# Self- and cross-attention of a decoder layer in one program: queries turned by DMA, the layer norm moved between engines

## What was changed

Both attention stages are put into one block, and the cross-attention part of each engine's program starts as soon as that engine's self-attention part is issued, with waits on semaphores of self-attention where memory is reused or data is read. The first bias rows are loaded during the last batch of self-attention. The query tile and `stack` (now padded to 128 columns a head) are transposed by DMA from SBUF to SBUF on the SyncE queue, in place of TensorE and ScalarE, and the pipeline before the logits is one or two quarters longer. In the layer norm, VectorE gives the row sum with the residual sum, ScalarE the sum of squares and the normalised tile, GpSimd three operations on one column; before, VectorE took the statistics and GpSimd normalised the tile. The running maximum of the output is kept in four columns and merged once a unit. SyncE's program is unrolled instead of looped.

```diff
+                if isinstance(b, int) and b == BATCH - 1:
+                    pool.dma_start(b_rows[:, j], bias_rows[:, j * P:(j + 1) * P, :].rearrange("h p k -> p h k")).then_inc(
+                        rows_in[j], 16)
...
+            def turn_heads(s, b, t):
+                if not inside(4 * s + b, t):
+                    return
+                tile = 4 * (4 * s + b) + t
+                sp.wait_ge(q16_ready, tile + 1)
+                if tile >= 2:
+                    sp.wait_ge(mx_done, 8 * (tile - 1))
+                sp.dma_start_transpose(q_heads[:, t % 2].rearrange("p (c r) -> p c r", r=P),
+                                       q16[:, t % 2]).then_inc(qT_in[t % 2], 16)
+
+            def turn_stack(s, b, t):
+                n = 4 * s + b
+                if not inside(n, t):
+                    return
+                tile = 4 * n + t
+                sp.wait_ge(mx_ready, 8 * (tile + 1))
+                sp.wait_ge(high_ready, tile + 1)
+                sp.wait_ge(low_ready, tile + 1)
+                if n >= 2:
+                    sp.wait_ge(lg_done, 20 * (n - 1))
+                sp.dma_start_transpose(qs[:, n % 2, :, t * P:(t + 1) * P],
+                                       stack[:, t % 2].rearrange("p h d -> p (h d)")).then_inc(st_in[t % 2], 16)
+
             def load_x1(s, b, t):
                 if not inside(4 * s + b, t):
                     return
                 tile = 4 * (4 * s + b) + t
+                sp.wait_ge(done.x1_out[s % 2], 16 * (2 * b + s // 2 + 1))
                 if not (isinstance(s, int) and tile < 2):
...
-            sp.dma_start(ident_f[:], identity).then_inc(consts_in, 16)
+            sp.wait_ge(done.proj_done, done.jobs)
+            sp.wait_ge(done.rope_ready, 2 * done.blocks)
+            sp.dma_start(comb[:, 0, 0], identity).then_inc(consts_in, 16)
             load_x1(0, 0, 0)
+            sp.wait_ge(done.kb_out, 16 * BLOCKS)
             load_kb(0, 0)
             load_x1(0, 0, 1)
+            sp.wait_ge(done.ks_out, 16 * BLOCKS)
             load_ks(0, 0)
-            load_kb(1, 1)
...
+                n = 4 * s + b
+                if 4 * n + i == -7:
+                    sp.wait_ge(ident_ready, 2)
+                if 4 * n + i == -4:
+                    for j in range(2):
+                        sp.wait_ge(done.x1_out[j], 16 * done.blocks // 2)
+                    sp.wait_ge(done.ks_out, 16 * done.blocks)
+                    sp.wait_ge(done.kb_out, 16 * done.blocks)
+                    load_bias(0, 0)
+                    load_v(0, 0)
+                if 4 * n + i == -3:
+                    load_bias(0, 1)
+                    load_kb(1, 1)
+                turn_heads(*span_at(s, b, i, 6))
+                turn_stack(*span_at(s, b, i, 4))
+                if 4 * n + i >= -5:
+                    load_x1(*span_at(s, b, i, 7))
+                if n < 0:
+                    return
...
-            over_spans(sp, quarter)
+            for q in range(-8, QUARTERS + 9):
+                quarter(q // 16, q // 4 % 4, q % 4)
...
+                e = t % 2
+                pool.wait_ge(sq_ready, tile + 1)
+                pool.tensor_tensor(vare[:, e:e + 1], ssq[:, e:e + 1], eps[:], ALU.add).then_inc(vare_ready, 1)
                 pool.wait_ge(vare_ready, tile + 1)
-                pool.tensor_tensor(rstd[:, t % 2:t % 2 + 1], vare[:, t % 2:t % 2 + 1], minus_half[:],
-                                   ALU.pow).then_inc(rstd_ready, 1)
-
-            def finish(s, b, t):
+                if not (isinstance(tile, int) and tile < 2):
+                    pool.wait_ge(x2_ready, tile - 1)
+                pool.tensor_tensor(rstd[:, e:e + 1], vare[:, e:e + 1], minus_half[:], ALU.pow).then_inc(rstd_ready, 1)
+                pool.wait_ge(rstd_ready, tile + 1)
+                pool.tensor_tensor(nshift[:, e:e + 1], nmean[:, e, 0:1], rstd[:, e:e + 1],
+                                   ALU.mult).then_inc(nshift_ready, 1)
+
+            def store(s, b, t):
...
-                pool.wait_ge(rstd_ready, tile + 1)
-                if not (isinstance(tile, int) and tile < 2):
-                    pool.wait_ge(x2_out[e], 16 * (2 * (4 * s + b) + t // 2))
-                    pool.wait_ge(amax_part, tile - 1)
-                pool.tensor_tensor(spacer[:], minus_half[:], minus_half[:], ALU.mult)
-                pool.tensor_scalar(x2t[:, e], y[:, e], mv[:, e, 0:1], rstd[:, e:e + 1],
-                                   ALU.subtract, ALU.mult).then_inc(x2_ready, 1)
...
-                low_half(*span_at(s, b, i, 4))
                 combined_low(*span_at(s, b, i, -2))
+                store(*span_at(s, b, i, -8))
                 reciprocal_root(*span_at(s, b, i, -7))
-                finish(*span_at(s, b, i, -7))
+                low_half(*span_at(s, b, i, 6))
...
-            def copy_heads(nu, t):
-                if not inside(nu, t):
-                    return
-                tile = 4 * nu + t
-                act.wait_ge(qT_done, tile + 1)
-                if not (isinstance(tile, int) and tile < 2):
-                    act.wait_ge(mx_done, 8 * (tile - 1))
-                act.activation(q_heads[:, t % 2], ps_t16[:, 0:DIM], ACT.Copy).then_inc(qT_ready, 1)
-
-            def copy_stack(nu, t, eu, half):
-                if not inside(nu, t):
-                    return
-                tile = 4 * nu + t
-                act.wait_ge(st_done, 2 * tile + half + 1)
-                if not (isinstance(nu, int) and nu < 2):
-                    act.wait_ge(lg_done, 20 * (nu - 1))
-                act.activation(qs[:, eu, 8 * half:8 * half + 8, t * P:(t + 1) * P],
-                               ps_t16[0:STACK, :].rearrange("p (h t) -> p h t", t=P), ACT.Copy).then_inc(st_ready, 1)
 
             def weights(n, g, k):
...
+            def squares(nu, t):
...
+                act.wait_ge(mean_ready, tile + 1)
...
+                act.activation(sq_out[:], y[:, s], ACT.Square, bias=nmean[:, s, 1:2], scale=float(DIM) ** -0.5,
+                               accum_out=ssq[:, s:s + 1]).then_inc(sq_ready, 1)
+
+            def finish(nu, t):
+                if not inside(nu, t):
...
+                act.wait_ge(nshift_ready, tile + 1)
+                if not (isinstance(tile, int) and tile < 2):
+                    act.wait_ge(x2_out[s], 16 * (2 * nu + t // 2))
+                    act.wait_ge(amax_part, tile - 1)
+                act.activation(x2t[:, s], y[:, s], ACT.Identity, bias=nshift[:, s:s + 1],
+                               scale=rstd[:, s:s + 1]).then_inc(x2_ready, 1)
+
             def quarter(n, i, e):
                 copy_combined(*at(n, i, -3), (e + (i - 3) // 4) % 2)
                 weights(n, i, 0)
                 weights(n, i, 1)
-                copy_stack(*at(n, i, 3), (e + (i + 3) // 4) % 2, 1)
+                squares(*at(n, i, -7))
                 weights(n, i, 2)
                 combined_high(*at(n, i, -2))
                 weights(n, i, 3)
-                token_half(*at(n, i, 5))
-                copy_stack(n + 1, i, 1 - e, 0)
+                finish(*at(n, i, -7))
+                stack_halves(*at(n, i, 6))
                 weights(n, i, 4)
-                copy_heads(*at(n, i, 5))
-                stack_halves(*at(n, i, 5))
+                token_half(*at(n, i, 7))
 
             over_quarters(act, quarter)
...
                 dve.scalar_tensor_tensor(out=y[:, s], in0=ps_w[:], scalar=1.0 / WSCALE, in1=xres[:, s],
-                                         op0=ALU.mult, op1=ALU.add).then_inc(y_ready, 1)
+                                         op0=ALU.mult, op1=ALU.add, accum_out=ysum[:, s:s + 1]).then_inc(y_ready, 1)
                 dve.wait_ge(y_ready, tile + 1)
-                dve.bn_stats(bn[:, s], y[:, s]).then_inc(bn_ready, 1)
-                dve.wait_ge(bn_ready, tile + 1)
-                dve.memset(bn_spacer[:], 0.0)
-                dve.bn_aggr(mv[:, s], bn[:, s]).then_inc(mv_ready, 1)
-                dve.wait_ge(mv_ready, tile + 1)
                 if not (isinstance(tile, int) and tile < 2):
-                    dve.wait_ge(rstd_ready, tile - 1)
-                dve.tensor_scalar(vare[:, s:s + 1], mv[:, s, 1:2], EPS, None, ALU.add).then_inc(vare_ready, 1)
+                    dve.wait_ge(nshift_ready, tile - 1)
+                dve.tensor_tensor(nmean[:, s], ysum[:, s:s + 1].to_broadcast([P, 2]), mean_scale[:], ALU.mult).then_inc(mean_ready, 1)
 
...
-                dve.tensor_reduce(amax_t[:, t % 2:t % 2 + 1], x2t[:, t % 2], AX.X, ALU.max,
+                if t == 0 and not (isinstance(nu, int) and nu < 2):
+                    dve.wait_ge(amax_set, nu)
...
-            def running_max(nu, t):
-                if not inside(nu, t):
-                    return
-                tile = 4 * nu + t
-                dve.wait_ge(amax_part, tile + 1)
-                dve.wait_ge(amax_set, tile + 1)
-                dve.tensor_tensor(amax_run[:], amax_run[:], amax_t[:, t % 2:t % 2 + 1], ALU.max).then_inc(amax_set, 1)
```

(120 more changed lines are left out.)

114 lines of the change are left out of this document (39 added, 75 removed).

## The computation

```python
def _layernorm(x, axis=-1, eps=1e-05):
    m = jnp.mean(x, axis=axis, keepdims=True)
    v = jnp.var(x, axis=axis, keepdims=True)
    return (x - m) / jnp.sqrt(v + eps)
...
    def _L0_attn_ref(hidden_states, Wq, Wk, fc1_w, fc1_b, fc2_w, fc2_b):
...
        q = _apply_rope(q, pos, ROPE_BASE)
        k = _apply_rope(k, pos, ROPE_BASE)
        scores = jnp.einsum('bqhd,bkhd->bhqk', q.astype(jnp.float32), k.astype(jnp.float32)) / HDIM ** 0.5
        causal = jnp.tril(jnp.ones((l, l), dtype=bool))
        exp_qk = jnp.where(causal[None, None], jnp.exp(scores), 0.0)
        o = jnp.swapaxes(exp_qk.sum(axis=-1), 1, 2)
        o = jax.nn.relu(o @ fc1_w.T + fc1_b)
        return o @ fc2_w.T + fc2_b
...
    def _L0_xattn_ref(queries, keys, values, bias, w_out):
...
        logits = jnp.einsum('bhqd,bhkd->bhqk', q, k) + bias
        weights = jax.nn.softmax(logits * (1.0 / np.sqrt(hd)), axis=-1)
        attn = jnp.einsum('bhqk,bhkd->bhqd', weights, v)
...
        return combined @ w_out
...
    x = _layernorm(x + _L0_attn_ref(x, L0_attn_Wq, L0_attn_Wk, L0_attn_fc1_w, L0_attn_fc1_b, L0_attn_fc2_w, L0_attn_fc2_b), axis=-1)
    x = _layernorm(x + _L0_xattn_ref(x, ctx_1024, ctx_1024, fside_1x16xSxS2_0, L0_xattn_w_out), axis=-1)
    x = _layernorm(x + _L0_ffn_ref(x, L0_ffn_W_in, L0_ffn_b_in, L0_ffn_W_out, L0_ffn_b_out), axis=-1)
```

## Where the time went without the edit

| | |
|---|---|
| Median of 3 runs | 2410.01 us (2404.91 to 2417.49) |
| Profiled execution, its own time | 2429.9 us |
| Span of the profiled execution | 2428.3 us |
| TensorE clock granted, mean | 0.951 of full speed |
| TensorE matmuls busy | 2173.2 us (89%) |
| VectorE busy | 1763.1 us (73%) |
| ScalarE busy | 1237.1 us (51%) |
| GpSimd busy | 819.9 us (34%) |
| DMA queues, share of 16 engines | hardware 33.6%, software 20.5% |

### Its profile

One profiled execution on the slowest core, in us unless ns is written; L12 is line 12 of the kernel. 1 busy time (PEld: TensorE's weight loads), 2 busy tenths in 40 slices (PEclk: granted clock), 3 DMA queues, 4 the chain that ended last, 5 costly groups with the idle time before them and its releaser, 6 DMA issues. The chain is left out here.

```text
span 2428.3 us, 40263 instructions
## 1 busy us (share of the span) xinstructions
PE 2173.2 (89%) x13160; PEld 1234.9 (51%) x13184; DVE 1763.1 (73%) x3344; ACT 1237.1 (51%) x1714; POOL 819.9 (34%) x819
## 2 busy tenths in 40 slices
PE   7999999955999999999899918898899959999998
PEld 3444444423877777777677603343344424444443
DVE  6778696854787877778688744965565468888885
ACT  1444344444776766667576314343344355555551
POOL 2213122221254545445355622222222214433442
PEclk9999999987899999899899959999999989999999
DMA  6334333219256337336622248777788946666662
GB/s 219 125 108 149 116 132 114 98 64 247 67 128 189 116 105 185 103 105 141 183 95 75 79 157 277 225 247 223 234 266 252 265 156 229 226 227 227 233 227 84
DMA packets 219008, 406.52 MB, mean 167 GB/s; under 512 B 111526, under 2 KB 111814, under 8 KB 200416
## 3 DMA queue, kind: packets, MB, share of 16 engines
q1 hardware_dynamic: 154800, 244.18, 33.6%
q0 software_dynamic: 64048, 160.28, 20.5%
HBM read 259.00 MB, written 138.73 MB: 164 GB/s over the span
## 5 line engine op out<-in xcount | busy, mean ns | idle before, releaser
L1686 PE MATMUL ps_h<-xT,w 128*128 128x512 f16 x2048 | 461.5, 388 | 39.7 <-DMA xT<-x_lo 29.0
L1926 PE MATMUL ps<-w,g_hi 128*128 128x512 f16 x1024 | 389.3, 380 | 28.8 <-DVE g_lo L1864 28.8
L1926 PE MATMUL ps<-w,g_lo 128*128 128x512 f16 x1024 | 389.2, 380 | 0.0
L1686 PEld LDWEIGHTS ps_h<-xT,w 128*128 128x128 f16 x2048 | 202.9, 100 | 292.5 <-issue 42.6
L1517 ACT ACTIVATE h<-ps_h,b_in_sb,col_scale 128x512 f32<-128x512 f32 x256 | 197.9, 778 | 288.4 <-PE ps_h L1686 258.8
L1047 DVE TENSOR_REDUCE stack<-ps_m 128x2 f16<-128x308 f32 x512 | 244.7, 480 | 128.6 <-PE ps_m L1184 101.8
L1242 PEld LDWEIGHTS ps_o<-vm,pT 128*128 128x128 f32 x2048 | 290.8, 197 | 12.8
L1242 PE MATMUL ps_o<-vm,pT 128*128 128x33 f32 x2048 | 277.7, 261 | 0.0
L1593 DVE TENSOR_REDUCE amax_t<-h 128x1 f32<-128x2048 f32 x64 | 146.2, 2284 | 155.4 <-ACT h L1517 155.0
L1002 ACT ACTIVATE pT<-logit 128x512 f32<-128x512 f32 x320 | 198.6, 624 | 71.2 <-DVE logit L1060 70.7
L1812 ACT ACTIVATE g_hi<-g 128x2048 f16<-128x2048 f32 x64 | 122.2, 1910 | 174.1 <-DVE g L1855 153.7
(11 more groups left out here) (180 smaller groups left out, 4213.8 us busy)
## 6 DMA issues: line engine op xcount, KB each, us to landing
hidden<-h POOLq DMA_DIRECT2D x64, 1024.0 KB, 7.2
hT<-hidden SPq DMA_DIRECT2D x64, 1024.0 KB, 6.6
xc<-x_cols SPq DMA_DIRECT2D x16, 1024.0 KB, 5.2
xr<-x_rows SPq DMA_DIRECT2D x16, 1024.0 KB, 5.5
x_rows<-x POOLq DMA_DIRECT2D x16, 1024.0 KB, 4.8
x1t<-x_rows SPq DMA_DIRECT2D x64, 256.0 KB, 5.2
bt_main<-bias_main SPq DMA_DIRECT2D x16, 1024.0 KB, 7.1
xres<-x_rows SPq DMA_DIRECT2D x64, 256.0 KB, 3.4
```

The costliest lines, as they stand in the source:

```text
L1686: mm = pe.matmul(ps_h[f % 4][:], w1[:, c, f * P:(f + 1) * P], xT[:, e, a, :, c, :], start=(a == 0 and c == 0), stop=(a == 1 and c == KC - 1))
L1926: mm = pe.matmul(ps[t][:], g[:, e, f, t * P:(t + 1) * P], w2[:, f, :], start=(f == 0 and a == 0), stop=(f == FC - 1 and a == 1))
```

## On the chip

Faster: a run takes 1.5% less time than it did.

The change made the kernel faster, by much less than forecast: 2380.8 us (median of 4 runs, 2366.2 to 2399.0) against 2413.8 us for the kernel before (2404.9 to 2417.9). The ratio is 0.985, with a 95% interval of 0.981 to 0.989; 33 us were gained where 105 were forecast. The profiled execution took 2366.2 us (span 2364.6). The two profiled spans are 64 us apart, twice the difference of the medians, because the one of before is above all its timed runs and the one of after is the fastest of its own. So the traces are read here for where the time goes, and the timed ratios for how much it is. On the chip of the first four experiments two of the seven runs of the kernel before were slow ones (2467.8 and 2479.5 us) and stand in its median of 2442.5 us, so there the comparison with the changed kernel on the same chip counts for more than the ratio.

What follows compares the result with a forecast made beforehand. TensorE was taken to bound cross-attention; 80 us from transposes, 10 from waits and 20 between the stages, less 5 for the longer prologue, made 105 us. The forecast was 2305 us, with a range of 2250 to 2425.

Steps and rivals of the forecast that it cites:

- The direction: Whole kernel: faster by over 0.5% at 0.78, within 0.5% at 0.06, slower at 0.16.
- the saving on TensorE: Cross-attention: twenty transposes fewer per quarter, about 1.17 us; 75 us over 64 quarters at full clock, nearly 80 at 0.95.
- TensorE would stay the only limit of a quarter: Cross-attention: TensorE bounds it, busy 456.3 of 480 us; VectorE (378.9) and ScalarE (316.6) stand off the path.
- its waits would shrink by 10 us: Cross-attention: less work on VectorE and ScalarE returns some waits that interrupt TensorE, 10 us added.
- the new transfers would fit beside the old ones at the price of a load: Each cross-attention quarter: turning 128 KB and 512 KB fits in 10.3 us, as a 616 KB load takes 8.4 us.
- the transition between the stages: Self-attention to cross-attention: 20 of 24 us given back, 5 us taken by the pipeline's longer prologue.
- The early load of bias rows and the missing meeting of engines: Between the attention stages: earlier bias rows and engines not meeting give back 20 of the 24 us.
- the longer pipeline: Start of cross-attention: the longer prologue, with two DMA trips in it, takes 5 us back.
- The rival of the forecast: Cross-attention: turned transfers outlast a quarter, 14.5 us against 13, adding 96 us less 20; about 2485 us; slower 0.16.

Runs made afterwards that it cites:

- the first four experiments: Changed kernel again (2403.8 us); against it, normalised tile a quarter later on ScalarE (2381.1), old layer norm (2385.0), stack turned for one head of sixteen (2362.0).

## Afterwards

### Why the prediction was wrong: the transposes left TensorE, and two new waits took most of the gain

The forecast was 2305 us, 105 us less than before; the measured kernel took 2380.8 against 2413.8 us, a gain of 33 us. The direction and the saving on TensorE were right. The steps that failed were that TensorE would stay the only limit of a quarter, so that its waits would shrink by 10 us, that the new transfers would fit beside the old ones at the price of a load, and what the transition between the stages would give.

**TensorE's work: right.** Twenty transposes fewer in each quarter were put at 1.17 us, and at 80 us in the sum. An undisturbed quarter with TensorE as its only limit took 11.51 us before (1300.55 to 1312.06) and 10.37 us (1008.19 to 1018.56) in the changed kernel with ScalarE's wait taken away: 1.14 us, or 73 us over 64 quarters. With both new waits taken away, the 63 steps from quarter to quarter took 654.9 us in the trace, against 768.5 before the change, and the ratio to the kernel before was 0.948. That is 0.036 below the 0.984 of the changed kernel, or nearly 90 us.

**The main cause of the small gain, first half: DMA traffic.** The prediction held that 640 KB to be turned in each quarter would fit, going by a load of 616 KB that lands in 8.4 us and by DMA engines 48% busy. With the turned stack cut to one head of sixteen the kernel took 2362.0 us, where the changed kernel took 2403.8 on the same chip: 42 us. Three things were missed. First, the price by the byte: the turned bytes go in packets of about 250 bytes, and in the middle of the stage the hardware queue took 31.1% of the DMA engines for 48.2 MB before and 62.7% for 76.4 MB after, an estimate of 1.7 times the engine time for a turned byte. The whole DMA share rose from 0.48 to 0.80. Second, the company: over the middle of the stage as a whole 512 KB land in 3.8 us (median), but where the 616 KB loads of bias rows are under way the turned stack lands after 6.7 us and the turned query after 7.0 us. Third, who waits: the turned stack's landing frees a buffer that ScalarE writes, and the load for VectorE's residual sum stands behind it in SyncE's queue. In the kernel whose normalised tile was moved a quarter later, ScalarE waited 28.8 us of 480 for such landings and VectorE 8.1 us for the load; with one head of sixteen, no engine waited for a DMA in that stretch. Quarters over 14 us fell from six to one among 49. The Trainium skill (DMA: Bandwidth & Descriptors, "Latency and other measured facts") gives 261 GB/s for a transposing DMA with a strided middle dimension and 350 to 400 GB/s for a contiguous one. The medians here agree with the lower figure: 128 KB land in 2.3 us and 512 KB in 3.8 us, which makes 384 KB in 1.5 us, an estimate of about 260 GB/s. By that figure alone the transfers fit, too; the loss lies in what runs beside them and waits for them.

**The main cause, second half: an engine off the path was made to wait in front of work that is on it.** The prediction counted ScalarE's busy time, which did fall (305 us of 480 against 317), and added 10 us for waits that would end. What counted was the order on ScalarE. The normalised tile there waits 2.57 us for three small operations of GpSimd, which queue behind a 1.16 us subtraction and the issue of a store, and the last exponential of the group stands behind the tile. TensorE's value matmuls wait for that exponential (0.38 us in the quarter shown), and the quarter without a longer wait is 10.8 to 11.2 us instead of 10.4. With that one instruction moved to the next quarter, the kernel took 2381.1 us against 2403.8 on the same chip, 23 us less. With the whole old layer norm put back on VectorE and GpSimd it took 2385.0 us, 19 us less, so as it was placed the new layer norm cost time. The rival that VectorE had been the limit fell with it, as VectorE then had 422 us of 480 and the quarters still took 10.4 to 10.6.

**The two halves together.** With both edits in one kernel, it took 2321.7 us against 2445.5 us before the change, a ratio of 0.948, where the forecast was 0.956. So these two losses are large enough for the whole miss. That the total then comes out near the forecast is partly luck, as two of its terms were off in opposite directions. The kernel before already lost time to waits of its own: in the middle of its stage TensorE was idle for 24 us of 480 and its clock was 0.95 (which comes to another 24 us, by an estimate; this execution took 16 us more than the median of the timed ones), among others behind ScalarE's copy of the transposed stack. With both edits 8 idle us and a clock of 1.00 were left, so ending these waits was worth several times the 10 us of the forecast, while the stage's start gave half of what was forecast. The changed kernel, with 32 idle us and 0.98, had traded the old waits for new ones. The clock carries part of each loss: it falls behind some of TensorE's gaps (not all: after a wait of 2.17 us at 1105 us it stayed at 1.00). In the long quarter at 1053 us a wait of 1.57 us came ahead of 5 us at a granted clock of 0.50, that is 1.2 instead of 2.4 GHz, and TensorE's busy time in this quarter was 15.4 us for 10.4 us of work. The two edits gave 23 and 42 us alone and 85 to 90 us together, on another chip; the interval of the ratio allows the sum, so whether the clock makes the losses more than additive stays open. The Trainium skill (TensorE: Matmul & The Clock Gate, "The HAM clock gate") says that throttled is the default state and that activity releases it; the trace agrees, with 0.50 behind the wait, 0.82 over the next 5.3 us, in which TensorE was busy throughout, and 1.00 in the kernel without such waits.

**Between the stages: mis-sized.** The early load of bias rows and the missing meeting of engines were put at 20 us and the longer pipeline at 5 us lost, 15 net. The first maxima did come 16.6 us earlier, but from them to the first logits it took 33.6 us instead of 24.9, with waits of up to 4.54 us for turned tiles. The net is 7.9 us: 16.6 in place of 20, and 8.7 lost in place of 5. With the two stages in blocks of their own again, the first logits came 9.8 us later in the trace, and the ratio to the kernel before was 0.983, against 0.984 with the merge; the timing does not resolve the difference.

**The rival of the forecast** was that turned transfers would take more than a quarter, 14.5 us against 13, which made 2485 us. It had the right suspect and the wrong size: the turned stack lands after 3.8 us as a median and 6.7 us beside the large loads, and the quarters took 11.3 us on average. Its 13 us for the kernel before was also above the 12.2 us between quarters in that trace.

What stays open: the run with the small turn changed both the bytes moved and the time of an issue on SyncE, so whether the busy DMA engines or the held queue does more of the harm was not told apart; a kernel with the loads issued ahead of the turned stack would do it. The parts of the gain that come from the longer pipeline before the logits and from SyncE's unrolled program were not measured alone.

### What to carry to other kernels

Work moved to an engine with time to spare has to be placed as well as counted: if its input comes from a third engine within the same round, and an instruction that the bottleneck needs stands behind it, the wait is handed on; moved one round later it cost nothing here and gave 23 us. Before traffic is added to DMA queues, price it by a transfer of its own kind where a trace has one, look at the stretches in which the largest loads run and not at the mean share, and at what stands behind the new transfer in its queue. When a forecast gain stays away, compare the undisturbed rounds and the long rounds separately, in the kernel before as well: here they had different causes, and the kernel before had ten of the long ones where the changed kernel had five.

### What the runs showed of the hardware that was not expected

A transposing DMA from SBUF to SBUF lands soon (medians over the middle of the stage: 512 KB in 3.8 us, 128 KB and 32 KB both in 2.3 us from issue to landing), but it moves in packets of about 250 bytes, and its issue takes 1.6 us of SyncE's queue as a median and up to 6.2 us, as the view of the turned stack after the change shows (duration of the issue in ns as min/median/max):

```profile
L814 SPq DMA_TRANSPOSE qs<-stack x64: 1317/1630/6182, 557.4 to 1261.1; - x64
```

The issue of 5.22 us that was shown fell in a stretch where the DMA share was 1.29. With one head of sixteen the median issue was still 1.12 us. Taking away one cause of idle time on TensorE did not bring its clock back; in the kernel with only ScalarE's wait removed it was 0.94 in the middle of the stage (0.96 in the changed kernel on the same chip), with both waits removed 1.00.
